# Mixture of experts: every token through all eight experts, replaced by dispatch of each token to its two

### What is the reference?

```python
logits = flat @ router_w.T
probs = jax.nn.softmax(logits, axis=-1)
topk_probs, topk_idx = jax.lax.top_k(probs, TOP_K)
topk_probs = topk_probs / (jnp.sum(topk_probs, axis=-1, keepdims=True) + 1e-09)
onehot = jax.nn.one_hot(topk_idx, N_EXPERTS, dtype=flat.dtype)
gates = jnp.einsum('nk,nke->ne', topk_probs, onehot)
h1 = jnp.einsum('nc,ehc->neh', flat, w1)
h3 = jnp.einsum('nc,ehc->neh', flat, w3)
h = jax.nn.silu(h1) * h3
y = jnp.einsum('neh,ech->nec', h, w2)
out = jnp.einsum('ne,nec->nc', gates, y)
```

### Which lines change?

The router now runs before the first unit. It picks two experts per token by masks, counts tokens with matmuls against a triangular matrix, gives each token a slot in one of 23 blocks of 256 slots (a block belongs to one expert), and inverts this map with one-hot matmuls. The split token rows go to DRAM; each block gathers its 256 rows with two indirect DMAs, turns them on TensorE, and computes 3 units (256 slots x 256 hidden columns each). The block's expert weights (128 x 2304 float16) are copied from the table of all experts to a ring of three buffers by a DMA with a register address. Results are scattered to DRAM by two indirect DMAs a block, read back in token order and weighed. The low half of the hidden values moves from GpSimd to VectorE. The weights' layout changes to one expert at a time, with hidden width padded to 768.

```diff
+BS = 256
+NB = (ROUTES * TOK - E) // BS + E
+BU = HT // 2
+UNITS = NB * BU
+RB = 3
+            def load_weights(b):
+                if b >= RB:
+                    sp.wait_ge(s("m_y"), b - RB + 1)
+                e = sp.value_load(owner[0:1, b:b + 1], min_val=0, max_val=E - 1)
+                sp.dma_start(wb[:, b % RB, :], wx[:, bass.ds(e * WX, WX)]).then_inc(s(f"m_w{b % RB}"), 16)
...
+            def turn_rows(b):
+                pe.wait_ge(s(f"m_g{b % RB}"), 16 * NT * (b // RB + 1))
+                pe.wait_ge(s("m_xb"), b)
...
+            turn_rows(0)
             for u in range(UNITS + MLAG):
                 if u < UNITS:
                     first(u)
                 if u >= MLAG:
                     second(u - MLAG)
+                if u % BU == 1 and u // BU + 1 < NB:
+                    turn_rows(u // BU + 1)
...
+            def gather(b):
+                if b >= RB:
+                    gp.wait_ge(s("m_turn"), b - RB + 1)
+                for t in range(NT):
+                    at = b * NT + t
+                    gp.indirect_dma_start(rows[:, b % RB, t, :], None, xrows[:, :],
+                                          bass.IndirectOffsetOnAxis(gidx[:, at:at + 1], 0))\
+                        .then_inc(s(f"m_g{b % RB}"), 16)
+            def scatter(b):
+                gp.wait_ge(s("m_ysum"), b + 1)
+                for t in range(NT):
+                    at = b * NT + t
+                    gp.indirect_dma_start(yrows[:, :], bass.IndirectOffsetOnAxis(sidx[:, at:at + 1], 0),
+                                          ysum[:, b % RB, t, :], None, bounds_check=ROUTES * TOK - 1, oob_is_err=False)\
+                        .then_inc(s(f"m_s{b % RB}"), 16)
...
+            for b in range(RB):
+                gather(b)
+            gp.wait_ge(s("m_idx"), 2)
+            for b in range(NB):
+                if b + RB < NB:
+                    gather(b + RB)
+                scatter(b)
...
+            def low(u):
+                dve.wait_ge(s("m_hh"), u + 1)
+                nc.vector.tensor_tensor(hl[:, u % MR, :], hid[:, u % MR, :], hh[:, u % MR, :], ALU.subtract)\
+                    .then_inc(s("m_hl"), 1)
+            for u in range(UNITS):
+                ...
+                if u > 0:
+                    low(u - 1)
+                if i == 1 and b > 1:
+                    sum_result(b - 2)
...
-            for u in range(UNITS):
-                gp.wait_ge(s("m_hh"), u + 1)
-                nc.gpsimd.tensor_tensor(hl[:, u % MR, :], hid[:, u % MR, :], hh[:, u % MR, :], ALU.subtract)\
-                    .then_inc(s("m_hl"), 1)
```

More of the change, by code:

```diff
@@ L58 @@
 W2B = PT + 1
-W13K = 2 * PH // CHUNK
-W2K = W2B * C // CHUNK
+HT = FT + 1
+WM = HT * 128
+WX = 2 * WM + HT * C * 2
+W2CHUNK = HT * C
+W13K = 4 * WM // CHUNK
+W2K = 2
+MAXK = 2 * W13K + 4 * W2CHUNK // CHUNK
 PAIRK = W13K + W2K
 RELOAD = 12
-MAXIMA = (4, 4 + 2 * PAIRK + RELOAD)
-POWER = MAXIMA[1] + 2 * PAIRK
+MAXIMA = (4, 4 + MAXK + RELOAD)
+POWER = MAXIMA[1] + MAXK
+LOADS = 24
 SPLIT = (POWER + 16, POWER + 16 + 2 * PAIRK + RELOAD)
@@ L79 @@
 HSCALE = 2.0 ** 15 / (2 * C) ** 2
[L80 to L85, removed]
+TOK = B * T
+ROUTES = 2
+TILES = ROUTES * TOK // 128
+BS = 256
+NT = BS // 128
+NB = (ROUTES * TOK - E) // BS + E
+SLOT_TILES = NB * NT
+BU = HT // 2
+UNITS = NB * BU
+RB = 3
+ROUTED = 35
+BIG = 3.0e38
+ROUND = 1.5 * 2.0 ** 23
 def build(nc, x, consts, conv_w, conv_b, sample_w, bn, lstm_u, lstm_v, lstm_b, router, w13, w2, out):
@@ L145, in build @@
         wmax = sb("wmax", [P, 2])
-        wpart = sb("wpart", [P, PAIRS * PAIRK])
+        wpart = sb("wpart", [P, 2 * MAXK])
         wpow = sb("wpow", [1, 3, 2])
         wsc = sb("wsc", [P, 8])
[L151 to L155, removed]
+        w13s = sb("w13s", [P, 2, 2, 2, WM])
+        w2f = sb("w2f", [P, 2, 2, HT, C])
+        wx = sb("wx", [P, E * WX], F16)
+        fold = sb("fold", [P, P], F16)
+        one16 = sb("one16", [P, P], F16)
+        unit16 = sb("unit16", [P, P], F16)
+        count = sb("count", [P, P], I32)
+        count16 = sb("count16", [P, P], F16)
+        names = sb("names", [P, 16], I32)
+        value16 = sb("value16", [P, ROUTES, 16], F16)
+        level = sb("level", [P, E])
+        ones256 = sb("ones256", [P, 256])
+        chosen = sb("chosen", [P, E, ROUTES, 16], F16)
+        place16 = sb("place16", [P, 2, TILES], F16)
+        gidx = sb("gidx", [P, SLOT_TILES], I32)
+        sidx = sb("sidx", [P, SLOT_TILES], I32)
+        owner = sb("owner", [1, NB], I32)
+        gate = sb("gate", [P, ROUTES, 16])
+        xrows = nc.dram_tensor("xrows", [TOK, 2 * C], F16)
+        yrows = nc.dram_tensor("yrows", [ROUTES * TOK, C], F32)
         hid = sb("hid", [P, MR, 512])
@@ L183, in build @@
         gt = xc[:, :].rearrange("p (k g e) -> p k g e", k=8, e=E)
-        small = spare[:, 0:128].rearrange("p (k g) -> p k g", k=8)
-        g1 = spare[:, 128:256].rearrange("p (j h e) -> p j h e", j=8, h=2)
+        red = [spare[:, 16 * k:16 * k + 16] for k in range(8)]
+        col8 = [spare[:, 128 + E * k:128 + E * k + E] for k in range(6)]
+        where = spare[:, 192:192 + TILES]
+        tile_no = spare[:, 224:224 + TILES]
+        empty = spare[:, 304:304 + SLOT_TILES]
+        found = spare[0:1, 352:352 + NB]
         def place(p, g):
@@ L202, in build, with turns @@
                 s(f"c{l}_{n}")
[L203 to L206, removed]
+        for n in ("mean", "xc", "sq", "var", "sd", "rs", "rb", "rt", "xn"):
+            s(f"n_{n}")
+        for n in ("mean", "xc", "sq", "var", "sd", "xn"):
+            s(f"n2_{n}")
+        def turns(l, each):
+            return (0, 1, 1, 2)[l] * each
         for n in ("ld_const", "ld_mean", "ld_x", "ld_conv", "ld_lstm", "ld_w0", "ld_w1", "ld_w2", "ld_late",
@@ L278, in load_pair @@
             def load_pair(e, signal):
+                src = w13[e].rearrange("c (m n) -> c m n", m=2)
+                src2 = w2[e].rearrange("p (a c) -> p a c", c=C)
                 for hf in range(2):
-                    sp.dma_start(w13s[hf * C:hf * C + C, e % 2, :], w13[e]).then_inc(s(signal), 16)
-                sp.dma_start(w2f[:, e % 2, :, :], w2[e]).then_inc(s(signal), 16)
+                    for k in range(2):
+                        dst = w13s[hf * C:hf * C + C, e % 2, k, :, :]
+                        sp.dma_start(dst[:, :, 0:FT * 128], src[:, :, k * FT * 128:(k + 1) * FT * 128])\
+                            .then_inc(s(signal), 16)
+                        sp.dma_start(dst[:, :, FT * 128:WM], src[:, :, 2 * FT * 128:PH]).then_inc(s(signal), 16)
+                for k in range(2):
+                    sp.dma_start(w2f[:, e % 2, k, 0:FT, :], src2[:, k * FT:(k + 1) * FT, :]).then_inc(s(signal), 16)
+                    sp.dma_start(w2f[:, e % 2, k, FT, :], src2[:, 2 * FT + k, :])\
+                        .then_inc(s(signal), 16)
             for e in range(2):
                 load_pair(e, "ld_w0")
-            sp.wait_ge(s("w_part"), 2 * PAIRK)
+            sp.wait_ge(s("w_part"), MAXK)
             for e in range(2, 4):
@@ L291, in _, with store_rows @@
                 load_pair(e, "ld_w2")
+            def store_rows(q):
+                sp.wait_ge(s("m_low"), q + 1)
+                sp.dma_start(xrows[:, :].rearrange("(p g) n -> p g n", g=16)[:, 8 * q:8 * q + 8, :],
+                             xr[:, 8 * q:8 * q + 8, :, :].rearrange("p g k c -> p g (k c)")).then_inc(s("m_rows"), 16)
+            def load_weights(b):
[3 more added lines that the diff above has]
+                sp.dma_start(wb[:, b % RB, :], wx[:, bass.ds(e * WX, WX)]).then_inc(s(f"m_w{b % RB}"), 16)
+            for q in range(2):
+                store_rows(q)
+            sp.wait_ge(s("m_owner"), 1)
+            sp.wait_ge(s("w_split"), PAIRS)
+            for b in range(NB):
+                load_weights(b)
+            for r in range(RB):
+                sp.wait_ge(s(f"m_s{r}"), 16 * NT * ((NB - 1 - r) // RB + 1))
+            token_rows = yrows[:, :].rearrange("(k p g) c -> p k g c", k=ROUTES, g=16)
+            for q in range(2):
+                for k in range(ROUTES):
+                    sp.dma_start(ytok[:, k, 8 * q:8 * q + 8, :], token_rows[:, k, 8 * q:8 * q + 8, :])\
+                        .then_inc(s(f"m_yt{q}"), 16)
             for q in range(2):
@@ L585, in _ @@
             mm.then_inc(s("m_log"), 1)
-            pe.wait_ge(s("w_split"), PAIRS)
+            for q in range(2):
+                for j in range(4):
+                    mm = nc.tensor.transpose(bank[3 + q][:, j * 128:j * 128 + 128],
+                                             xn[:, q * 512 + j * 128:q * 512 + j * 128 + 128], ident[:, :])
+                mm.then_inc(s("m_xt"), 1)
+            pe.wait_ge(s("l_scaled"), 11)
+            pe.wait_ge(s("m_mask"), ROUTES)
+            masks = chosen[:, :, :, :].rearrange("p e k g -> p (e k g)")
@@ new lines, in _ @@
+            nc.tensor.matmul(bank[5][:, 0:256], one16[:, :], masks, start=True, stop=True).then_inc(s("m_tot"), 1)
```

(219 more changed lines are left out.)

240 lines of the change are left out of this document (128 added, 112 removed).

### Where does the old version spend its time?

The page is one execution under the profiler, slowest core; times in us unless marked ns, Lnnn a source line. Parts: engine busy times, 40 slices in busy tenths (PEclk is TensorE's granted clock), DMA queues, the critical chain, the costliest instruction groups (busy, mean ns, idle before and its releaser), DMA issues.

```text
span 935.3 us, 17749 instructions
## 1 busy us (share of the span) xinstructions
PE 794.6 (85%) x6356; PEld 592.1 (63%) x6356; DVE 572.7 (61%) x1748; ACT 556.7 (60%) x1667; POOL 367.7 (39%) x299
## 2 busy tenths in 40 slices
PE   5799987777777777778888867999899999999996
PEld 3487875555565565556656655889656666666664
DVE  3798854545645646634444446887477676767765
ACT  3666752333335536534434446777588888888884
POOL 0887630000000000001100004886168888888885
PEclk7999995555555555555555556999879999999999
DMA  9000000051000330000000000000000000000000
GB/s 228 22 2 1 2 1 1 1 121 37 1 1 1 80 80 1 0 1 1 1 1 1 1 1 0 2 2 1 2 1 1 2 1 1 2 12 2 2 1 12
DMA packets 4734, 14.80 MB, mean 16 GB/s; under 512 B 997, under 2 KB 2726, under 8 KB 3878
## 3 DMA queue, kind: packets, MB, share of 16 engines
q1 hardware_dynamic: 4358, 13.54, 6.2%
q10 hardware_dynamic: 288, 0.13, 0.1%
HBM read 13.14 MB, written 0.52 MB: 15 GB/s over the span
## 4 chain that ended last, share of the span: by engine, by line
PE 65%; DVE 15%; ACT 11%; issue 7%; DVEq 1%; DMA 1%; POOL 0%; POOLq 0%; SPq 0%; ACTq 0%
PE bank L553 10%; PE bank L616 8%; PE bank L598 8%; PE bank L599 8%; PE bank L378 6%; PE bank L555 6%; PE bank L395 6%; DVE bank L1328 5%; DVE hr L1332 4%; ACT bank L885 4%; PE bank L343 4%; ACT bank L889 4%; PE bank L519 2%; PE bank L365 1%; DVE hid L1099 1%
## 5 line engine op out<-in xcount | busy, mean ns | idle before, releaser
L1017 POOL TENSOR_TENSOR zw<-hid,zw 128x512 f16<-128x512 f32 x176 | 204.4, 1162 | 37.6 <-ACT zw L939 21.9
L553 PE MATMUL bank<-hr,lv 64*64 64x8 f32 x512 | 96.7, 261 | 98.4 <-DVE hr L1332 98.0
L977 POOL TENSOR_TENSOR st<-tent,tentx 128x768 f32<-128x768 f32 x72 | 112.5, 1592 | 171.7 <-DVE tentx L1091 123.4
L1476 DVE SCALAR_TENSOR_TENSOR hid<-bank,wsc,st 128x512 f32<-128x512 f32 x176 | 132.1, 751 | 68.7 <-ACT st L943 63.1
L553 PEld LDWEIGHTS bank<-hr,lv 64*64 64x64 f32 x512 | 72.5, 200 | 157.6 <-DVE hr L1332 157.3
L885 ACT ACTIVATE bank<-bank 64x16 f32<-64x16 f32 x256 | 39.2, 153 | 196.3 <-PE bank L555 196.0
L943 ACT ACTIVATE st<-bank,wsc 128x512 f32<-128x512 f32 x176 | 120.8, 687 | 27.8 <-PE bank L599 10.2
L598 PE MATMUL bank<-st,wh 128*128 128x512 f16 x352 | 135.4, 385 | 1.6 <-DVE hid L1476 1.6
L599 PE MATMUL bank<-st,wl 128*128 128x512 f16 x352 | 135.4, 385 | 0.0
L977 POOL TENSOR_TENSOR st<-sq 128x768 f32<-128x768 f32 x9 | 13.2, 1496 | 307.8 <-DVE sq L1317 307.8
L1328 DVE TENSOR_TENSOR_SCAN bank<-bank,scan_add 64x24 f32<-64x24 f32 x256 | 52.9, 207 | 125.8 <-ACT bank L885 125.5
(11 more groups left out here) (183 smaller groups left out, 1339.9 us busy)
## 6 DMA issues: line engine op xcount, KB each, us to landing
w13s<-w SPq DMA_DIRECT2D x12, 704.0 KB, 8.9
w2f<-w SPq DMA_DIRECT2D x6, 384.0 KB, 10.1
samw<-sample_w SPq DMA_DIRECT2D x2, 288.0 KB, 4.1
xs<-x SPq DMA_DIRECT2D x2, 256.0 KB, 4.4
out<-xs SPq DMA_DIRECT2D x4, 128.0 KB, 2.4
convw<-conv_w SPq DMA_DIRECT2D x2, 162.0 KB
tent_c<-consts SPq DMA_DIRECT2D x1, 288.0 KB, 3.8
lu<-lstm_u SPq DMA_DIRECT2D x1, 192.0 KB
```

What stands on the lines that cost most here:

```text
L553: nc.tensor.matmul(both[:, 0, t, :], lv[:, C:2 * C], prev, start=False, stop=True, skip_group_check=True)
L977: nc.gpsimd.tensor_tensor(st[p][:, t, k:k + KG, :].rearrange("p k (y x) -> p k y x", x=16), ty, tx, ALU.mult)\
L1017: nc.gpsimd.tensor_tensor(hl[:, u % MR, :], hid[:, u % MR, :], hh[:, u % MR, :], ALU.subtract)\
L1476: nc.vector.scalar_tensor_tensor(out=hid[:, u % MR, :], in0=bank[2 + u % 2][:, :], scalar=wsc[:, 5:6], in1=silu[:, u % 2, :], op0=ALU.mult ...
```

### What were the times without the change?

| | |
|---|---|
| time, median of 3 runs | 942.0 us (939.2 to 942.93) |
| the profiled execution, time and span | 937.08 us, 935.3 us |
| PE, DVE, ACT, POOL busy, share of the span | 85%, 61%, 60%, 39% |
| first router operation on VectorE / last sums begin | 681.3 us / 927.3 us |

### Did it help?

Run time went down by 2.6%.

| | before | after |
|---|---|---|
| time, median of 4 runs | 941.06 us (939.2 to 942.93) | 916.15 us (915.32 to 917.53) |
| ratio, 95% interval | | 0.9737 (0.9712 to 0.9762) |
| span of the profiled execution | 935.3 us | 913.6 us |
| first router operation | 681.3 us | 686.6 us |
| first product of the first unit | 681.3 us | 715.4 us |

The kernel became 2.6% faster, a good third of what was forecast. The spans divide as follows: 5.3 us more ahead of the router, 28.8 us of routing ahead of the first unit (the router formerly ran beside the units), 70.1 us less in the units (175.9 for 246.0, the latter between the two lines of the earlier trace rows), 14.3 us more behind them (22.3 for 8.0). The sum is -21.7 us, the difference of the spans.

A forecast was written before the change was run, and what follows sets the result against it. TensorE was taken to set the expert stage's pace before, GpSimd's in-order scatters and gathers to hold up blocks after. Sum: 942 - 246 + 143 + 25 + 9 + 2 = 875 us; stated 872 us, range 840 to 915.

The forecast's parts named there:

- TensorE's units set the pace before, and that fewer of them pay: Expert stage: TensorE sets the pace at 1.40 us a unit; 69 units replace 176, 97 us for 246.
- An undisturbed block: Expert stage: a block of 3 units takes about 4.8 us if nothing waits.
- VectorE's subtraction: In each unit: VectorE takes over GpSimd's subtraction, 0.65 us beside 751 ns.
- The block becomes about 6.2 us, 143 us for 23: Expert stage: GpSimd issues scatters then gathers in order, so rows arrive late for the turn; 6.2 us a block.
- The transfers were as guessed: Gathers and scatters: a guess of 1 us of issue each on GpSimd and 2 to 4 us to land.
- the copies of the weights, 576 KB a block, fit beside the rest: In each block: the 576 KB weight copy fits if it moves at half or more of the load's pace.
- Routing ahead of the first unit: Before the first unit: about 35 small VectorE operations, large comparisons, a gather and a turn; 25 us added.
- The end: Behind the units: last scatter, reload from DRAM, product and turn; about 9 us more than the 8 us before.
- Ahead of the stage: Before the recurrence: constants made on GpSimd may cost 2 us.
- The way to the other side: Indirect transfers cost GpSimd 2.4 us or more each: block 9.6 us, 23 blocks 221 us, about 953 us; slower 0.06.

### Why was the prediction wrong?

The direction was right, and the size was not: 875 us by the sum, 872 us stated with a range of 840 to 915, and 916.15 us measured. The main cause of the measured outcome has two sides. The kernel became faster because 69 units (each with as many matmul columns as before) replace 176: they now take 175.9 us and not 246.0. It became only 2.6% faster because GpSimd issues the gathers behind scatters that wait for late sums, so that TensorE idles 3.6 to 6 us for its rows at every second block of three units: with each scatter put one turn later in GpSimd's queue, and nothing else changed, the kernel took 863.4 us.

- That TensorE's units set the pace before, and that fewer of them pay: right. An undisturbed block was forecast at 4.8 us; before the first wait two took 4.3 and 4.8 us. VectorE's subtraction, put at 0.65 us, took 0.68.
- "The block becomes about 6.2 us, 143 us for 23": this is the step that failed. The mechanism was the forecast one, in-order issue on GpSimd, but the term was mis-sized: the 23 blocks took 175.9 us, 7.65 us each, 32.9 us more than the term; all terms together came out 45 us too low against the spans (routing 3.8, end 5.3 and the stages ahead 3.3 are the others). The 6.2 us had been given without a working of the loop. The transfers were as guessed (1.0 us of issue with a gap of 0.3, 2.1 to 4.3 us to land). One thing left out is TensorE's clock. While TensorE waited for the rows the granted clock fell to its lower level (0.50, or 1.2 GHz, in the 3 us behind one wait, and 1.00 2.2 us later), and the eight 256-column matmuls behind the wait took 1.89 us in place of 1.05. Those units lead to the sum that the next scatter waits for, so the delay feeds itself. In a pair of blocks whose wait was filled with unread matmuls, turn to sum took 5.62 us for 7.87, and the pair 13.17 us for 15.35. That is 6.6 us a block, near the forecast 6.2, but it is one pair and not the stage. With 8 unread matmuls ahead of every wait the whole kernel took 900.4 us: by that the clock accounts for about 14 of the 33 us. The forecast had no term either for the 4.6 us between a block's last product and the start of its sum (in part at the lower clock), which ScalarE and VectorE have behind work of later units, nor for 0.8 us between the end of the sum and the start of its scatter. No run moved these, so how the other 19 us divide stays open. The term also takes all blocks alike, and in the trace only every second one waited.
- The Trainium skill, in "TensorE: Matmul & The Clock Gate", section "HAM oscillation — how this bites in real kernels", describes a matmul loop that waits for a DMA at every tile and so starts each tile at half clock. The trace agrees, though here it is every second block: behind each of ten waits of 3.6 to 6 us the eight matmuls took 1.89 us, and 1.05 at the full clock.
- That the copies of the weights, 576 KB a block, fit beside the rest: right. They landed in 3.2 us, and without 20 of the 23 the time was 914.6 us. The margin given, half the pace of the load before, does not follow from that load's 8.9 us for 704 KB: 576 KB would take 7.3 us at that pace and 14.6 at half of it, over two blocks of 6.2 us. As the copies were that much quicker, it did not matter.
- Routing ahead of the first unit: 25 us forecast, 28.8 us measured. The small operations took mostly 0.2 to 0.4 us, near the forecast 0.3, and the five large comparisons that build the slot map 1.2 to 1.7 us each, 6.6 together for about 7 forecast. One comparison of 184 elements on a single partition took 2.79 us, far above a small operation, while GpSimd multiplied beside it; the cause was not tried.
- The end: 9 us more forecast, 14.3 us measured. When the last product was done GpSimd still had four of its last six scatters to issue, one per 1.3 us, until 897.1 us; the reload from DRAM then landed in 4 us.
- Ahead of the stage: 2 us forecast, 5.3 us in this trace. GpSimd's constants take 2.2 us (137.5 to 139.7 us), and the first convolution ended 2.5 us later already, before them. In the traces of the four variants, whose work up to here is the same, the router began only 1.4 to 4.1 us later than before, so part of the 5.3 is scatter between executions.
- The way to the other side, indirect transfers of 2.4 us or more of GpSimd's time each, did not occur: 1.3 us with the gap. The time nevertheless came out beyond the range's upper end, 1 us above 915, by the loop and not by the price of a transfer.

### What carries over to other kernels?

GpSimd issued its gathers and scatters here in its program's order: where one engine issues both, put a gather that is ready ahead of a scatter that must wait, or the loop runs at the latency of result, scatter, gather and turn (15.35 us for two blocks here). Moving the scatter by one turn was worth about 50 us by the ratios to the kernel before, and then the issue itself (four a block at 1.36 us) became the limit. When a wait on TensorE is part of such a loop, cost the work behind it at the lower clock (1.89 us for 1.05 here), and ask whether that work leads to the next release.

### What was not expected of the hardware?

- Unread matmuls can pay: 8 of them ahead of each of 19 waits, 1.9 us a block, took about 14 us from the time, as the granted clock stayed at 0.97 to 1.00 instead of 0.84. Where they stood in blocks that hardly waited the gain was lost again: 18 ahead of every second block made the first two pairs of blocks about 2.2 us shorter each, and 18 blocks took 144.2 us against 142.2 without them.
- A DMA that copies 576 KB from SBUF to SBUF landed in a median of 3.2 us beside indirect transfers, and without 20 of the 23 copies the gathers' median landing stayed 2.5 us.
- Issues of indirect transfers of 128 rows followed each other on GpSimd at 1.25 us at the fastest in the stretches read (0.94 us and a gap of 0.3).
